# Wide attention's query tiles: large and small by turns in place of up and down

**Profiler page.** How to read it: one execution, slowest core, us unless ns; L and a number is a source line. 1 busy time by engine, 2 the same in 40 slices (tenths; PEclk the granted TensorE clock), 3 DMA queues, 4 the chain that set the end, 5 groups by cost and what they waited for, 6 DMA issues and landing times. The chain is left out here.

```text
span 5909.7 us, 83300 instructions
## 1 busy us (share of the span) xinstructions
PE 4502.3 (76%) x30341; PEld 2890.5 (49%) x30341; DVE 4088.8 (69%) x8423; ACT 2752.5 (47%) x6039; POOL 1902.9 (32%) x1563
## 2 busy tenths in 40 slices
PE   4454478988777678988777678998777686999776
PEld 2333345666534454666533454666533453666334
DVE  6999957877787746888788556888788655223630
ACT  2343424766344543666445351666444360554333
POOL 2555512444323421444233430444332431000001
PEclk7555679999888789999878798999878798999888
DMA  3000001000301120000121121000021211000312
GB/s 124 11 12 26 1 22 25 18 13 15 57 12 64 47 98 22 13 13 23 34 36 35 65 65 64 13 13 13 15 54 20 84 34 48 17 10 10 63 63 72
DMA packets 113333, 213.58 MB, mean 36 GB/s; under 512 B 25729, under 2 KB 70633, under 8 KB 109553
## 3 DMA queue, kind: packets, MB, share of 16 engines
q1 hardware_dynamic: 104736, 190.94, 11.8%
q0 software_dynamic: 6144, 16.79, 0.9%
q10 hardware_dynamic: 2048, 0.53, 0.0%
HBM read 154.38 MB, written 49.73 MB: 35 GB/s over the span
## 5 line engine op out<-in xcount | busy, mean ns | idle before, releaser
L1525 DVE MAX8 vals<-work 128x8 f32<-128x128 f32 (+7 forms) x1536 | 1080.5, 743 | 0.2
L1914 POOL TENSOR_SCALAR keep<-ssb,vals 128x128 bf16<-128x128 f32 (+7 forms) x512 | 875.2, 1721 | 0.0
L474 PE MATMUL ring<-ident,pr 128*128 128x128 f32 x2304 | 490.4, 333 | 437.6 <-POOL pr L1919 386.3
L1539 DVE MATCH_REPLACE8 work<-vals,work 128x128 f32<-128x128 f32 (+7 forms) x1024 | 750.8, 739 | 0.0
L1901 POOL TENSOR_TENSOR pool_step<-ones 128x2 f32<-128x2 f32 x256 | 49.6, 194 | 2135.5 <-DVE vals L1525 2134.7
L579 PE MATMUL pA<-SC 128*128 128x512 f32 (+3 forms) x1536 | 617.6, 511 | 82.7 <-DVE SC L1687 42.3
L1919 POOL TENSOR_TENSOR pr<-keep,pr 128x128 f32<-128x128 bf16 (+7 forms) x512 | 647.2, 1285 | 0.0
L474 PEld LDWEIGHTS ring<-ident,pr 128*128 128x128 f32 x2304 | 333.6, 170 | 589.8 <-POOL pr L1919 410.7
L1525 DVE MAX8 vals<-ssb 128x8 f32<-128x128 f32 (+7 forms) x512 | 363.0, 750 | 326.6 <-ACT ssb L1135 310.9
L1673 DVE TENSOR_REDUCE nmax<-pA 128x1 f32<-128x1024 f32 (+7 forms) x512 | 385.1, 752 | 260.1 <-PE pA L580 248.6
L1147 ACT ACTIVATE prT<-ring 128x512 f32<-128x512 f32 (+1 forms) x768 | 381.3, 499 | 387.7 <-PE ring L474 386.4
(11 more groups left out here) (232 smaller groups left out, 8263.9 us busy)
## 6 DMA issues: line engine op xcount, KB each, us to landing
SC<-in_w SPq DMA_DIRECT2D x64, 512.0 KB, 7.2
stage<-parts SPq DMA_DIRECT2D x384, 64.0 KB, 2.4
parts<-SC SPq DMA_DIRECT2D x72, 256.0 KB, 2.8
SC<-parts SPq DMA_DIRECT2D x144, 128.0 KB, 7.9
SC<-in_wqkv SPq DMA_DIRECT2D x32, 384.0 KB, 2.9
rows_out<-SC SPq DMA_DIRECT2D x92, 128.0 KB, 1.7
SC<-rows_in SPq DMA_DIRECT2D x20, 512.0 KB, 3.9
SC<-in_ffn_we SPq DMA_DIRECT2D x4, 2048.0 KB, 10.4
```

The source lines that it names most:

```text
L474: mm = pe.transpose(r[:, blk % 4 * P:blk % 4 * P + P], pr0[:, p % 2, blk * P:blk * P + P], ident[:, :])
L1525: m = v.max(vals0[:, y, i, 8 * n:8 * n + 8], src[:, lo:hi])
L1539: done[i] = cht.mark(v.match_replace(out=work0[:, lo:hi], in_to_replace=vals0[:, y, i, 8 * n:8 * n + 8], in_values=src[:, lo:hi], imm_valu ...
L1914: pool.tensor_scalar(keep0[:, lo:hi], ssb0[:, p % 2, lo:hi], vals0[:, p % 2, i, TOPK - 1:TOPK], None, ALU.is_ge).then_inc(s["k"], 1)
```

**Starting point.**

| | us |
|---|---|
| median of 3 runs (lowest, highest) | 5912.43 (5905.48, 5912.55) |
| the profiled execution's own time | 5911.64 |
| its span | 5909.7 |
| TensorE matmul busy | 4502.3 (76%) |
| VectorE busy | 4088.8 (69%) |
| ScalarE busy | 2752.5 (47%) |
| GpSimd busy | 1902.9 (32%) |

**Computes.**

```python
def _L1_attn_ref(x, W_qkv, b_qkv, W_out, b_out):     # the wide attention
    HIDDEN, NUM_HEADS, HEAD_SIZE = 256, 16, 64
    B, S, _ = x.shape                                # 4, 1024
    qkv = (x @ W_qkv + b_qkv).reshape(B, S, 3 * NUM_HEADS, HEAD_SIZE)
    Q, K, V = qkv[:, :, :16, :], qkv[:, :, 16:32, :], qkv[:, :, 32:, :]
    scores = jnp.einsum('bqhi,bkhi->bhqk', Q, K) / jnp.sqrt(jnp.float32(HEAD_SIZE))
    scores = scores + jnp.triu(jnp.full((S, S), -10000.0, dtype=scores.dtype), k=1)
    probs = jax.nn.softmax(scores, axis=-1)
    vals = jnp.einsum('bkhi,bhqk->bqhi', V, probs).reshape(B, S, NUM_HEADS * HEAD_SIZE)
    return vals @ W_out + b_out

# layer 0: x = x + ga * topk_attention(h); x = x + gb * experts(h)
# layer 1:
h = _layernorm(x, axis=-1) * (1 + ca) + sa
x = x + ga * _L1_attn_ref(h, ...)                    # "wide"
h = _layernorm(x, axis=-1) * (1 + cb) + sb
x = x + gb * _L1_ffn_ref(h, ...)                     # "flip" attention and "moe"
```

**Patch.** Tiles are taken in another order within each group. Every place that goes from a unit to its tile reads the same tuple, on all engines; the units per group, the ticks beside them and the widths of the eight tiles stay.

```diff
@@ class Wide
     HG = 2
     GROUPS = 8
     UNITS = 16
-    ORDER = (0, 2, 4, 6, 7, 5, 3, 1)
+    ORDER = (1, 6, 2, 7, 3, 5, 4, 0)
 
     def unit(self, u):
         return self.ORDER[u // 2], u % 2
```

**Predicted.** TensorE was taken to set the pace. Waits shorter by 27 us in three wide stages and 3 us in the last, less 8 us back, gave net 22 us: 5890 us, range 5860 to 5915.

**Outcome.** Change in run time: -0.46%.

| | us |
|---|---|
| before, median of 8 runs | 5912.49 (5904.92 to 5920.54) |
| after, median of 8 runs | 5886.07 (5882.13 to 5898.23) |
| ratio | 0.9954, 95% interval 0.9945 to 0.9963 |
| profiled execution after: span | 5888.3 (5909.7 before) |

26 us less, near the 22 us that were forecast. The stretches of the wide stages show at once that they did not come the way the forecast said. A stage is taken here from its first projection matmul (L624) to the first output projection (the matmul of L526 that reads Z).

What follows compares the result with a forecast made beforehand.

Steps and rivals of the forecast that it cites:

- 30 us of shorter waits: Wide stages: 9 us less TensorE waiting in each of three, 27 us, plus 3 us in the last.
- TensorE sets the pace, and no work is added: Wide attention: TensorE works 495.4 of 560 us in the first, 413.7 of 440 in the last; only its waits move.
- A third of the 28.1 us of waits for ScalarE goes: Three wide stages beside top-k: large pairs cover small pairs' latency, saving 9 us of 28.1 each, 27 us.
- The 8.9 us that the second scores of a group wait for VectorE's addition to V stays: Last wide stage: this 8.9 us wait stays, the addition's width being the same whichever tile comes first.
- 3 us in the last batch: Last wide stage, no top-k: only 5.0 + 3.3 us of waits for the exponential can go; 3 us taken.
- Large tiles behind small ones cost 8 us back: Large row maximum and exponential behind a small pair, and 128-column steps meeting ring banks shared with top-k: 8 us back.
- The other side: Small-to-large jumps: exponential late, three per group, 24 groups, some 0.5 us each: 36 us more, 5948 us; slower 0.14.
- The row that it rested on: Profile row for the first wide attention, where TensorE works 495.4 of 560 us, VectorE 459.7, ScalarE 368.0.

**Why the number came out and the reason did not.**

The forecast was 5890 us, 22 us less; measured were 5886.07 us, 26 us less, a ratio of 0.9954 (0.9945 to 0.9963). The sign was right, and so was the place for the most part (the three stages with top-k beside them). The mechanism was not, and that the total came near is luck. In the sum, 30 us of shorter waits less 8 us gave 22. In the traces, TensorE's idle time fell by about 6 us in all four wide stages together; the clock, which the sum had at nothing, gave back about 26 us, and about 10 us went into the same matmuls, which took longer at full clock.

**Main cause.** In each wide stage that has top-k beside it, TensorE works fewer microseconds at the lower of its two clocks, 1.2 GHz, which the old order fell to behind some of its waits. Time lost to that clock (busy time x (1 - granted clock), summed over slices of 1 us) fell from 17.5 to 9.4 us in the first stage and the low-clock stretches past the stage's start from eight to three, while idle time fell by only 1.3 us and the stage by 7.2 (576.5 to 569.3 us). With the old order kept and 47 idle matmuls a stage put before the five waits behind which the new order no longer has the low clock, time lost to the clock fell to the same 9.4 us, the stage to 569.5 us and the kernel to 5890.4 us against 5915.9 (ratio 0.9953, 0.9936 to 0.9969): the clock alone is worth the gain. Over whole executions the mean granted clock was 0.867 to 0.869 in all eight of the new order and 0.861 to 0.866 in forty of the old.

**What of the change brings it.** It is the two end tiles of each group, tile 1 first and tile 0 last, not the alternation of large and small tiles. The alternation with the old end tiles (0 first, 1 last) took 5921.9 us against 5918.1 (ratio 1.0001), and an up-and-down order with the new end tiles 5890.2 us (ratio 0.9959). The end tiles cut TensorE's idle time: by 5.0 us a stage without alternation and by 2.5 us with it. With alternation, they also go with fewer low-clock stretches, 9.4 us lost against 16.3 (11.0 in the third batch of that kernel); without it, 16.5 us lost remained and the gain was in the waits. How the end tiles bring the clock back where large and small tiles alternate is not shown, and no run here lets me foresee from an order which of the two it gets.

Point by point:

- "TensorE sets the pace, and no work is added": right. The same 4061 matmuls run, and more matmuls than the waits have room for make the stage longer: with the old order and 94 idle matmuls a stage (21 us) it took 576.4 us, with 47 (11.6 us) 569.5. At full clock the alternating orders need about 2 us a stage more for the same matmuls (496.4 to 496.7 against 494.2 to 494.3); what makes that is open.
- "A third of the 28.1 us of waits for ScalarE goes, 9 us a stage, because large tiles cover the latency of small ones": wrong, and the step that failed. Those waits fell by 2.5 us (to 25.6), and the wait of top-k's transposes grew from 5.1 to 9.7 us, which took it back. Alternation alone, with the old end tiles, left more idle time than the old order (66.0 us against 64.8). In the new order idle time as a whole fell by 1.3 us.
- "The 8.9 us that the second scores of a group wait for VectorE's addition to V stays, since the addition is as wide whichever tile comes first": wrong. It fell to 7.2 us in the last stage and from 11.1 to 8.8 us in the first. The addition is as long as before (1.22 us), but the scores of the first unit are run while it goes on, and with 256 columns in place of 128 more of TensorE's work lies under it. The up-and-down order with the new end tiles shows this without any top-k: in the last stage this wait fell by 1.7 us and the one for the exponential by 1.3 (5.0 to 3.7 us), idle time as a whole by 1.9 us.
- "3 us in the last batch": wrong, 413.1 and 413.2 us. The new end tiles in an up-and-down order gave 3.0 us there (410.1 us; 1.9 us of idle time and 1.7 of clock, less 0.6), and the alternation took 3.1 back (0.9 us of idle time, the rest in the matmuls at full clock).
- "Large tiles behind small ones cost 8 us back": right that alternation costs, but with the new end tiles it is about 11 us of idle time (3.7 us in each of three stages, against the up-and-down order with the same end tiles), which the clock repaid, and 3.1 us in the last stage; with the old end tiles it is 1.2 us of idle time in the first stage.
- The other side, an exponential late once in each jump from a small tile to a large one, 36 us more: did not come. The wait of the scores for the exponential had 15 cases and 8.8 us in the first stage, against 22 and 11.4.
- Missing from the forecast: the clock. The row that it rested on had 0.98 for the first wide stage, which looked like nothing; 0.02 of some 500 us of work is 10 us a stage.

The page "TensorE: Matmul & The Clock Gate" of the Trainium skill says, in its section "HAM oscillation — how this bites in real kernels", that waits between bursts of matmuls can send TensorE back to half its clock, so that the work after the wait pays as well. This case's trace agrees: behind a wait of 1.9 us near 1298 us, the old order's next 5 us of work ran at a granted clock of 0.66, and at 1.00 once idle matmuls had filled all but 0.35 us of that wait. It does not agree for every wait: behind 3.5 us near 1464 us the new order's clock stayed at 1.00.

**What to carry to other kernels.**

Where TensorE sets the pace, look at its granted clock in slices of a few microseconds, not as the mean of a stage: a mean of 0.97 against one of 0.98 held the whole gain here. When a reordering changes two things (here alternation and end tiles), run each alone before believing the reason it was made for: the named one was worth nothing by itself. Put the larger of two small tiles where TensorE has to wait for another engine anyway (about 3 us of idle time a stage here), and the smallest where a chain must drain (about 2 us, and next to nothing in the stage without top-k).

**What was not expected of the hardware.**

- Adding work can shorten a stage. 47 matmuls that nothing reads, about 11 us of TensorE time a stage, made the stage 7.0 us shorter, as they lay in waits (idle time fell by 10.5 us) and the clock behind them stayed at 2.4 GHz; 94 of them (21 us) took all of it back.
- The length of a wait does not decide by itself whether the clock falls. It fell behind waits of 1.6 and 1.8 us in the old order and not behind one of 3.5 us in the new one; what decides between them is open.
- One program can differ from batch to batch by this: with alternation and the old end tiles the same stage took 577.3 us in the first batch and 573.4 in the third, with 16.3 and 11.0 us lost to the clock.
- Outside the wide stages the time moves without a change of code there: from the end of the first wide stage to the start of the second, the profiled executions took 788.0 to 798.4 us. A profiled span by itself can't carry a claim of a few microseconds. The stages are steadier, within 0.7 us from batch to batch in six of the eight kernels, but apart by 3.9 and 2.0 us in the other two.
